# Routing logits taken from attention's own products, token rows stored batch by batch, expert weights loaded into attention's buffers

## The chip, the cores and the metric

The kernel runs on one core of one Trainium2 chip. The metric is device time in microseconds (us) of one execution of the whole program, measured around it; the profile's span lies within that time. Engines are named as in the profile: PE is TensorE's matmul queue (PEld its weight loads), DVE is VectorE, ACT is ScalarE, POOL is GpSimd, SP is SyncE, which only issues DMAs here.

## The reference, cut to what matters

The input x is 8 batches of 512 tokens with 128 features, all in float32. Four residual stages follow one another: attention, a mixture of experts (MoE), an RWKV-like recurrence, and the same MoE with the same weights once more.

```python
x = x + attn_a(layernorm(x))     # 16 heads: causal linear attention and a 64-token sliding window
x = x + ffn(layernorm(x))        # MoE, first pass
x = x + attn_b(layernorm(x))     # recurrence along time
x = x + ffn(layernorm(x))        # MoE, second pass

# attn_a(x): h = rmsnorm(x, norm_w); q, k, v = h @ Wq, h @ Wk, h @ Wv
#   lin, win = the two attentions;  return x + concat([lin, win]) @ Wout
# ffn(x):    logits = x @ router_w + router_b        (128 features -> 8 experts)
#   e = argmax(logits); p = max(softmax(logits))
#   return p * ((silu(a) * g) @ w2[e])   with a, g = split(x @ w1[e])
```

## The kernel before, in words

The program is written engine by engine: each engine has its own instruction queue, run in order, and they meet at semaphores. A stage is a block; at its end all engines meet. `build` (L74) runs five blocks: attention (`build_attention`, L188), first routing (`build_route`, L849), first experts with the recurrence behind them (`build_experts`, L1056), second routing, second experts.

**Attention** works through a list of jobs that `plan` (L136) writes out by hand. All engines walk this same list in the same order and each does its part of a job. Jobs name a bank (slot 0 to 5) of PSUM for their result; PE's `take` (L633) makes PE wait, before it writes a bank, until the reader of the bank's last content has finished. An opening of 12 jobs turns batches 0 and 1 and makes their projections ("proj", one 128x512 product each; ACT copies the first part, L502, and DVE takes the remainder, L585, which frees the bank) and the values of batch 0 ("v", four 128x128 products, L746, copied out by ACT, L509). Ahead of the first unit of batch 0 PE runs 44 dummy products (`AWAKE`, L753). Then each batch b has 16 units, each in two halves (a = 0, 1): 12 linear ones (scores L647, squared by ACT L520, masked by POOL L459) and 4 windowed ones (L661, ACT L524); the products with the values (`unit_sums`, L695) follow three units later. Between the units stand other jobs: "turn" and "proj" of batch b+2, "v" of batch b+1, "norm", "back" and "out" of batch b-1 (transposes, division on DVE L606 to L608, ACT copy L513, then 16 matmuls L819 with Wout and DVE's addition into X, L615), and from unit 8 on "max" of batch b+1 (scores L669 and L676 into banks 4 and 5 both, DVE reduction L618, 1.23 us). The small jobs alternate between banks 4 and 5 (`extra` in `plan`). Behind the last unit of the last batch come its four "norm", two "back" and one "out". SP stores the projections to DRAM and reads them back in the layout of the units (L303 to L348); q, k and k2 of a batch live in buffers of even and odd batches.

**First routing** begins when attention has ended. SP loads the router's weights, stores X as the second half of 4096 rows in DRAM (L900, row 128t + p for tile t, partition p), loads the recurrence's small weights and then all experts' weights (6 MB, L906 and L907). DVE and POOL normalise X again (`normalise_tokens`, L825; `norm_scale`, L841), PE transposes it (L961) and multiplies it with the router's weights (L966), ACT copying the transposes out (L945). DVE adds the bias (L993) and begins a long chain of small steps on [128, 32 x 8] logits: maximum (L994), one-hot, softmax's denominator (L1004, L1005; `pmax` goes into column 128 of `xn`, L1006), counts, positions, and a token list per slot (to L1053). When `pmax` is ready SP stores the normalised tokens with that column (L910). The experts' block starts when DVE's chain and SP's stores are done; POOL then gathers rows by the token list (L1098).

Of the kernel before, what the change touches and what calls it, by code (L numbers as in the profile page):

```python
# [3 lines left out]

# [8 lines left out]
P = 128  # L13
B = 8
# [13 lines left out]
E = 8  # L28
# [45 lines left out]
def build(nc, x_in, norm_w, Wq, Wk, Wv, Wqf, Wkf, Wout, xk_in, xv_in, time_decay, time_first,  # L74
# [6 lines left out]
    with ExitStack() as ctx:  # L81
        def sb(name, shape, dt=F32):
# [9 lines left out]

        tokens = sb("tokens", [P, SLOTS, 2], U32)
        expert = sb("expert", [1, SLOTS], I32)
        pmax = sb("pmax", [P, NT])
        spent = build_attention(nc, x_tiles, norm_w, Wq, Wk, Wv, Wqf, Wkf, Wout, X, ident, identb, mv, rstd, stats, half)
        w1s = sb("w1s", [P, E, 2, FFN])
        w2s = sb("w2s", [P, E, KF, P])
        xn = sb("xn", [P, NT, P + 1])
        mixing = Mixing(nc, ctx, time_decay, time_first, (mix_k, mix_v, mix_r), (Wk_b, Wv_b, Wr_b, Wo_b))  # L100
        build_route(nc, "ffn1", X, xn, ident, mv, rstd, stats, half, router_w, router_b, tokens, expert,
                    pmax, xn_dram["ffn1"], (w1, w2, w1s, w2s), mixing, spent)
        build_experts(nc, "ffn1", ident, w1s, w2s, expert, tokens, xn_dram["ffn1"], x2_dram,
                      (X, x2_dram, xn, ident, mv, rstd, stats, half, mixing))
        build_route(nc, "ffn2", X, xn, ident, mv, rstd, stats, half, router_w, router_b, tokens, expert,
                    pmax, xn_dram["ffn2"])
        build_experts(nc, "ffn2", ident, w1s, w2s, expert, tokens, xn_dram["ffn2"], out_rows)
# [28 lines left out]
def plan():  # L136
# [4 lines left out]
               ("proj", 1, 2, 0), ("v", 0, 0, 0)]  # L141
    jobs = [(*job, k % 6) for k, job in enumerate(opening)]
    side = [4]

    def extra(kind, b, n):
        jobs.append((kind, b, n, 0, side[0]))
        side[0] = 9 - side[0]

    for b in range(B):
        behind, after, ahead = b > 0, b + 1 < B, b + 2 < B  # L150
        for n in range(UNITS):
# [36 lines left out]
def build_attention(nc, x_tiles, norm_w, Wq, Wk, Wv, Wqf, Wkf, Wout, X, ident, identb, mv, rstd, stats, half):  # L188
# [17 lines left out]
    with ExitStack() as ctx:  # L206
# [12 lines left out]
        qs = [sb(f"qs{u}", [P, NP, T], BF16) for u in range(2)]  # L219
        ks = [sb(f"ks{u}", [P, WIN + NP * T], BF16) for u in range(2)]  # L220
        k2s = [sb(f"k2s{u}", [P, NP, T], BF16) for u in range(2)]
        maskq = sb("maskq", [P, NW, P], BF16)
        vpad = [sb(f"vpad{u}", [P, NW, H, 32]) for u in range(2)]
        prob = sb("prob", [P, RP, 2, 1024])
        parts = sb("parts", [P, 2, 3, PARTS, T], BF16)
        rem = sb("rem", [P, 3, T])
# [9 lines left out]
        wo = sb("wo", [P, 2, P])  # L236
# [1302 lines left out]
```

## Time and profile before

| | us |
|---|---|
| median of 3 runs | 860.36 |
| lowest and highest run | 855.78, 861.97 |
| the profiled execution, its own time | 858.89 |
| span of the profile | 856.9 |
| PE busy in the span | 710.3 (83%) |
| DVE busy | 481.6 (56%) |
| ACT busy | 417.1 (49%) |
| POOL busy | 393.9 (46%) |

All times of the profile are counted from the start of the span. The profiled execution took 1.99 us more than its span and lies 1.47 us below the median. Attention fills the span from 0 to 406, the first routing from 406 to 454, the first experts and the recurrence from 454 to 674, the second routing to 722, the second experts the rest.

### The profile page before, as it was taken

Reading aid. Unit: us, or ns where it says so; the run is one execution under the profiler, and the core shown is the slowest. Engines: PE = TensorE matmul, PEld = TensorE weight load, DVE = VectorE, ACT = ScalarE, POOL = GpSimd, SP = SyncE. Lnnn points to the kernel's source line nnn. Section 1 sums busy time; section 2 is a strip of 40 time slices with the busy share of each in tenths; the row PEclk is TensorE's granted clock in tenths of the full one; section 3 lists DMA queues with packets and bytes.
Section 4 is the critical chain, followed back from the end, with each engine's and each line's share of the span. In section 5 each row is a group of like instructions: output and inputs, shape, how many; then the busy total and the mean of one; then the engine's idle time right before and its main releaser. Section 6 shows DMA issues by size and latency. Waiting matters only on the chain. (4 is left out here: it accounts for less than half of the span.)

```text
span 856.9 us, 23507 instructions
## 1 busy us (share of the span) xinstructions
PE 710.3 (83%) x9087; PEld 498.1 (58%) x9087; DVE 481.6 (56%) x1109; ACT 417.1 (49%) x595; POOL 393.9 (46%) x638
## 2 busy tenths in 40 slices
PE   5776999999998989997737999993997472999996
PEld 3332545454545445545726999992443372999995
DVE  6863455555555544523775555552899556455553
ACT  6344577767777767783113333332765111333331
POOL 6566142424242424250404666654686302566644
PEclk9897899999999999999557999996999655999999
DMA  5667443535344433000992222213000416222221
GB/s 163 154 178 179 94 135 78 154 74 134 85 115 119 123 88 74 6 4 3 213 285 56 65 66 64 66 48 107 1 0 1 83 18 118 55 64 65 65 52 24
DMA packets 67243, 74.49 MB, mean 87 GB/s; under 512 B 10812, under 2 KB 59582, under 8 KB 65025
## 3 DMA queue, kind: packets, MB, share of 16 engines
q1 hardware_dynamic: 60896, 58.07, 28.3%
q0 software_dynamic: 6240, 14.93, 6.5%
q8 instruction: 76, 1.25, 0.7%
q14 instruction: 31, 0.25, 0.1%
HBM read 40.63 MB, written 32.80 MB: 86 GB/s over the span
## 5 line engine op out<-in xcount | busy, mean ns | idle before, releaser
L520 ACT ACTIVATE prob<-scores 128x768 f32<-128x768 f32 (+1 forms) x192 | 165.1, 882 | 78.1 <-PE scores L647 76.9
L459 POOL TENSOR_SCALAR_AFFINE_SELECT prob<-prob 128x256 f32<-128x256 f32 x256 | 101.1, 410 | 202.3 <-ACT prob L520 200.6
L1206 PE MATMUL ffn_banks<-ffn_xTs,ffn_w1c 128*128 128x128 f32 x1248 | 156.8, 280 | 1.4 <-DVE ffn_xTs L1175 1.4
L1206 PEld LDWEIGHTS ffn_banks<-ffn_xTs,ffn_w1c 128*128 128x128 f32 x1248 | 149.9, 196 | 1.9 <-issue 1.9
L695 PE MATMUL acc<-prob,vpad 128*32 128x64 f32 (+4 forms) x3072 | 131.0, 300 | 9.6 <-issue 9.6
L1146 ACT ACTIVATE ffn_sa<-ffn_banks 128x512 f32<-128x512 f32 x78 | 46.6, 597 | 159.1 <-PE ffn_banks L1206 159.1
L618 DVE TENSOR_REDUCE mx<-scores 128x8 f32<-128x1024 f32 x64 | 78.4, 1224 | 75.3 <-PE scores L676 75.3
L1098 POOL DMA_INDIRECT ffn_xt<-ffn_xn_dram,tokens x78 | 76.4, 979 | 88.2 <-POOLq L853 32.6
L1217 PE MATMUL ffn_banks<-w2s,ffn_hgT 128*128 x624 | 89.9, 287 | 4.3 <-DVE ffn_hgT L1186 2.0
L1217 PEld LDWEIGHTS ffn_banks<-w2s,ffn_hgT 128*128 128x128 f32 x624 | 75.6, 191 | 22.0 <-issue 22.0
L524 ACT ACTIVATE prob<-scores 128x1024 f32<-128x1024 f32 x64 | 65.1, 1024 | 30.7 <-PE scores L661 29.0
L1186 DVE TENSOR_TENSOR ffn_hgT<-ffn_banks,ffn_sa 128x512 f32<-128x512 f32 x78 | 53.9, 691 | 43.8 <-PE ffn_banks L1206 43.8
L695 PEld LDWEIGHTS acc<-prob,vpad 128*32 128x32 f32 x3072 | 55.8, 110 | 37.1 <-issue 27.6
L647 PE MATMUL scores<-qs,k2s 48*128 48x256 bf16 (+3 forms) x512 | 69.0, 309 | 6.3 <-DVEq L586 2.2
L1158 DVE SCALAR_TENSOR_TENSOR ffn_yo<-ffn_banks,ffn_xt 128x128 f32<-128x128 f32 x78 | 27.5, 352 | 71.4 <-PE ffn_banks L1217 71.4
L1111 POOL DMA_INDIRECT out_dram<-ffn_yo,tokens x39 | 39.6, 1016 | 41.9 <-issue 23.2
L647 PEld LDWEIGHTS scores<-qs,k2s 48*128 48x128 bf16 x512 | 20.2, 94 | 65.1 <-issue 58.1
L1111 POOL DMA_INDIRECT x_dram<-ffn_yo,tokens x39 | 39.3, 1008 | 40.7 <-issue 23.3
L1137 ACT ACTIVATE ffn_w1c<-w1s 128x512 f32 x78 | 48.3, 622 | 9.0 <-PEq L853 8.5
L555 DVE COPY sums_sb<-acc 128x512 f32<-128x512 f32 x32 | 22.1, 690 | 28.1 <-PE acc L695 27.2
L669 PE MATMUL scores<-maskq,identb 64*64 64x512 bf16 x256 | 26.9, 408 | 13.2 <-DMA ks<-parts_dram 6.1
L1168 DVE COPY ffn_w1c<-w1s 128x512 f32 x78 | 32.8, 421 | 2.2 <-PEq L853 1.8
(211 smaller groups left out, 1093.0 us busy)
## 6 DMA issues: line engine op xcount, KB each, us to landing
parts_dram<-parts SPq DMA_DIRECT2D x40, 256.0 KB, 2.9
ks<-parts_dram SPq DMA_DIRECT2D x16, 384.0 KB, 4.6
qs<-parts_dram SPq DMA_DIRECT2D x14, 384.0 KB, 4.5
k2s<-parts_dram SPq DMA_DIRECT2D x14, 384.0 KB, 4.6
parts_dram<-parts SPq DMA_DIRECT2D x40, 128.0 KB, 2.9
ffn_xn_dram<-xn SPq DMA_DIRECT2D x8, 516.0 KB, 9.8
ffn_xn_dram<-X SPq DMA_DIRECT2D x8, 512.0 KB, 9.7
w1s<-in_L_ffn_w_dram SPq DMA_DIRECT2D x8, 512.0 KB, 8.0
```

Of the source, the lines that this page charges most:

```text
L459: sel = nc.gpsimd.affine_select(out=m, in_=m, compare_op=ALU.is_ge, fill=0.0, base=0, pattern=[[0, 2], [1, P]], channel_multiplier=-1)
L520: nc.scalar.activation(prob[:, n % RP, a, :].rearrange("p (h n) -> p h n", h=2)[:, :, 0:w], sc[:, slot:slot + 2, 0:w], ACT.Square, bias=1. ...
L524: nc.scalar.activation(prob[:, n % RP, a, :], wide(slot), ACT.Exp, scale=float(HD) ** -0.5)\
L618: V.tensor_reduce(mx[:, u, :, n, :], sc[:, slot:slot + 2, :].rearrange("p h (w k) -> p h w k", k=P), AX.X, ALU.max, negate=True).then_inc( ...
L647: mm = nc.tensor.matmul(sc[:, slot + hh, col:col + T - P * kc], k2s[u][rows, p, P * kc:P * kc + P], qs[u][rows, p, P * kc:], start=True, s ...
L695: mm = nc.tensor.matmul(acc[32 * g:32 * g + 32, j // 2, col:col + width], vpad[u][:, w, 4 * g + j, :], prob[:, n % RP, a, at[hh]:at[hh] + ...
L1098: nc.gpsimd.indirect_dma_start(out=xt[:, s % R, :], out_offset=None, in_=xn_dram, in_offset=bass.IndirectOffsetOnAxis(ap=tokens[:, s, 0:1] ...
L1111: nc.gpsimd.indirect_dma_start(out=rows_out, out_offset=bass.IndirectOffsetOnAxis(ap=tokens[:, s, 1:2], axis=0), in_=yo[:, s % R, :], in_o ...
L1137: nc.scalar.activation(w1c[:, s % 2, 0, :], w1s[:, bass.ds(e, 1)].rearrange("p e a n -> p (e a) n")[:, 0, :], ACT.Copy).then_inc(wa_s, 1)
L1186: nc.vector.tensor_tensor(hgT[:, s % Q].rearrange("p k n -> p (k n)"), up[:, s % 2, 1, :], sa[:, s % Q, :], ALU.mult).then_inc(hg_s, 1)
L1206: mm = nc.tensor.matmul(up[:, s % 2, a, P * k:P * k + P], w1c[:, s % 2, a, P * k:P * k + P], xT[:, s % R, :], start=True, stop=True)
L1217: mm = nc.tensor.matmul(y_ps[:, s % 2, 0:P], hgT[:, s % Q, k, :], w[:, k, :], start=k == 0, stop=k == KF - 1)
```

## The change

Three things are changed.

1. **Logits from attention.** The router's weights, centred over the features, are put beside Wv as eight more columns (`wv` is [128, 136]); the "v" product then also gives each token's part of the logit that comes from x (it is scaled by `unscale` later). Wout times these columns is put beside Wout (`wo` is [128, 2, 136]), so that "out" gives the attention's part. "out" on DVE adds both, a new job "stat" takes mean and variance of the finished batch, and a new job "xn" scales the logits and writes the normalised tokens. New jobs "rmean", "wturn" and "wlogit" make the extra columns. "v" and "out" now take both banks 4 and 5, as 136 columns of four tiles don't fit one. "rmean" stands last in the opening ahead of "v". The last batch's "back" 0 is put ahead of its "norm" 2 and 3. The first routing then begins at the maximum (L994 of the kernel before); the second keeps its own logits.
2. **Token rows per batch.** Row 32p + t of the DRAM table now belongs to tile t, partition p; each batch's rows (tokens, a zero column, X) are gathered in `rows` in SBUF and stored by SP during attention, one store of 128 contiguous pieces of 4112 bytes. In the first routing only the `pmax` column is stored: 4096 numbers of 4 bytes.
3. **Weights into spent buffers.** The experts' weights lie in a room that attention uses for the even batches' q, k, k2 and values; SP loads them during batch 7, when batch 6 no longer needs that room.

```diff
 # plan()
-               ("proj", 1, 2, 0), ("v", 0, 0, 0)]
+               ("proj", 1, 2, 0), ("rmean", 0, 0, 0)]
     jobs = [(*job, k % 6) for k, job in enumerate(opening)]
+    jobs.append(("v", 0, 0, 0, 4))
...
+    def both_banks(kind, b):
+        jobs.append((kind, b, 0, 0, 4))
...
                 if after:
-                    extra("v", b + 1, 0)
+                    both_banks("v", b + 1)
...
             if n == 7 and behind:
-                extra("out", b - 1, 0)
+                both_banks("out", b - 1)
...
+            if n == 8 and behind:
+                bankless("stat", b - 1)
+            if n == 10 and behind:
+                bankless("xn", b - 1)
+            if n == UNITS - 1 and not after:
+                extra("norm", b, 0)
+                extra("norm", b, 1)
+                extra("back", b, 0)
+            if (b, n) == (0, 12):
+                extra("wturn", 0, 0)
+            if (b, n) == (0, 13):
+                extra("wlogit", 0, 0)
             if n >= 8 and after:
                 jobs.append(("max", b + 1, n - 8, 0, 4))
-    for kind, count in (("norm", 4), ("back", 2), ("out", 1)):
-        for n in range(count):
-            extra(kind, B - 1, n)
+    jobs += [("norm", B - 1, 2, 0, 4), ("norm", B - 1, 3, 0, 5), ("back", B - 1, 1, 0, 0), ("out", B - 1, 0, 0, 2)]
+    bankless("stat", B - 1)
+    bankless("xn", B - 1)
 # build_attention, SP
+            def store_rows(b):
+                sp.wait_ge(rxn_s, b + 1)
+                sp.wait_ge(rcopy_s, b + 1)
+                sp.dma_start(rows_dram.rearrange("(p t) d -> p t d", p=P)[:, b * TPB:b * TPB + TPB, :],
+                             rows[:, b % 2]).then_inc(router.rows[b % 2], 16)
...
                     load_k2(b + 2)
+                    if b:
+                        store_rows(b - 1)
                     sp.wait_ge(exped, scores_read(b, NU - 1, 1))
                     load_q(b + 2)
                     load_k(b + 2)
...
+            sp.wait_ge(parts_s, 3 * B)
+            weights.load(sp)
+            store_rows(B - 2)
+            store_rows(B - 1)
 # POOL
+                if kind == "stat":
+                    part = slice(b * TPB, b * TPB + TPB)
+                    pool.wait_ge(rstat_s, b + 1)
+                    ch.link(nc.gpsimd.tensor_scalar(rstd[:, part], mv[:, part, 1], EPS_LN, None, ALU.add))
+                    nc.gpsimd.tensor_tensor(rstd[:, part], rstd[:, part], half[:, part], ALU.pow).then_inc(rscale_s, 1)
...
+                    nc.gpsimd.tensor_copy(rows[:, b % 2, :, P + 1:], X[:, part, :]).then_inc(rcopy_s, 1)
 # DVE
+                    V.tensor_tensor(X[:, part, :], quarters(slot)[:, :, 0:P], X[:, part, :], ALU.add).then_inc(added, 1)
+                    ch.link(V.tensor_tensor(hr[:, part, :], hr[:, part, :], unscale[:, part].unsqueeze(2).broadcast_to([P, TPB, E]),
+                                            ALU.mult))
+                    V.tensor_tensor(raw[:, u], quarters(slot)[:, :, P:P + E], hr[:, part, :], ALU.add).then_inc(raw_s, 1)
+                if kind == "stat":
+                    dve.wait_ge(added, b + 1)
+                    for t in range(b * TPB, b * TPB + TPB):
+                        st = V.bn_stats(stats[:, t, :], X[:, t, :])
...
+                if kind == "xn":
...
+                    ch.link(V.tensor_tensor(raw[:, u], raw[:, u], rstd[:, part].unsqueeze(2).broadcast_to([P, TPB, E]), ALU.mult))
+                    V.tensor_tensor(router.logit[:, part, :], raw[:, u], router.rb[:].unsqueeze(1).broadcast_to([P, TPB, E]), ALU.add)
...
+                        h = V.tensor_scalar(rows[:, u, t, 0:P], X[:, k, :], mv[:, k, 0:1], rstd[:, k:k + 1], ALU.subtract, ALU.mult)
+                    h.then_inc(rxn_s, 1)
+                if kind == "rmean":
+                    dve.wait_ge(rmean_ps, 1)
+                    dve.wait_ge(router.loaded, 32)
+                    V.tensor_tensor(wv[:, P:], router.rw[:], ps[:, 0:E], ALU.subtract).then_inc(rwc_s, 1)
 # PE
                 if kind == "v":
-                    take(slot, 1, vready, 2 * b + 2)
+                    take(slot, 2, vready, 3 * b + 3)
+                    if b == 0:
+                        pe.wait_ge(rwc_s, 1)
...
                 if kind == "out":
-                    take(slot, 1, added, b + 1)
+                    take(slot, 2, raw_s, b + 1)
 # build_route, SP, where the logits are there already
+                sp.wait_ge(pmax_s, 1)
+                with nc.allow_non_contiguous_dma("one number to a row"):
+                    sp.dma_start(row[:, :, P:P + 1], pmax[:].unsqueeze(2)).then_inc(xn_out, 16)
+                sp.wait_ge(weights.loaded, 32 * E)
+                sp.wait_ge(xn_out, 16)
 # build_route, DVE
-            normalise_tokens(nc, dve, ch, X, xn, stats, mv, rstd, stat_s, scale_s, xn_s)
-            dve.wait_ge(logit_s, B)
...
+            if not scored:
+                normalise_tokens(nc, dve, ch, X, xn, stats, mv, rstd, stat_s, scale_s, xn_s)
+                dve.wait_ge(logit_s, B)
```

## Rows read from the trace of the kernel before

**Rows 1.** Stages: stretch, length; busy PE, PEld, DVE, ACT, POOL; clock, DMA share, GB/s
```profile
120.00:340.00 220.00, 205.01 (x4153) 114.40 (x4152) 116.27 (x198) 159.93 (x197) 80.87 (x201) 1.00 0.44 110
398.00:433.00 35.00, 25.25 (x134) 23.54 (x132) 21.65 (x111) 5.97 (x10) 9.40 (x18) 0.64 0.77 179
```

**Rows 2.** Timeline of attention's end: start, length, engine, line, operation
```profile
399.82 0.42 DVE L608 TENSOR_TENSOR ytok<-scores,rden 128x256 f32<-128x256 f32 x1
...
402.28 0.63 PE L809 MATMUL scores<-ident,ytok 128*128 128x128 f32 x4 [0.32 <-DVE ytok L608]
...
403.59 2.05 PE L819 MATMUL scores<-wo,yT 128*128 128x128 f32 x16 [0.69 <-ACT yT L513]
405.68 0.69 DVE L615 TENSOR_TENSOR X<-scores,X 128x512 f32<-128x512 f32 x1 [3.55 <-PE scores L819]
...
406.73 1.64 DVE L67 BATCH_NORM_STATS2 stats<-X 128x6 f32<-128x128 f32 x8
```

**Rows 3.** Timeline of the first routing, from its logits on
```profile
433.70 0.42 DVE L994 TENSOR_REDUCE ffn_best<-ffn_logit 128x32 f32<-128x256 f32 x1
...
437.81 6.55 SPq L910 DMA_DIRECT2D ffn_xn_dram<-xn  x4
...
453.23 0.20 DVE L1053 SCALAR_TENSOR_TENSOR tokens<-ffn_found,ffn_low 128x39 uint32<-128x39 f32 x1
```

**Rows 4.** Timeline of the opening, up to the first unit's scores
```profile
19.31 1.12 PE L746 MATMUL scores<-wv,hT 128*128 128x128 f32 x8
...
20.27 9.66 PE L753 MATMUL acc<-identb 128*128 128x512 bf16 x44
...
30.82 0.39 PE L647 MATMUL scores<-qs,k2s 48*128 48x512 bf16 x2 [0.89 <-DMA qs<-parts_dram]
...
37.97 0.64 DVE L539 BATCH_NORM_AGGREGATE mv<-stats 128x2 f32<-128x6 f32 x8
```

**Rows 5.** Timeline of batch 0: first max, the turn of the maxima, batch 1's first max
```profile
44.93 0.41 PE L669 MATMUL scores<-maskq,identb 64*64 64x512 bf16 x4
...
62.53 0.27 PE L794 MATMUL scores<-ident,mx 128*64 128x128 f32 x1
...
70.20 0.64 PE L669 MATMUL scores<-maskq,identb 64*64 64x512 bf16 x4 [6.07 <-DMA ks<-parts_dram]
```

**Rows 6.** Timeline around "v" of a middle batch
```profile
154.81 1.10 PE L741 MATMUL scores<-hT,wkp 128*128 128x512 f32 x2 [0.32 <-DVE ytok L608]
...
155.75 1.13 PE L746 MATMUL scores<-wv,hT 128*128 128x128 f32 x8
...
156.57 0.69 DVE L585 TENSOR_TENSOR rem<-scores,parts 128x512 f32<-128x512 f32 x1 [0.96 <-ACT parts L502]
...
156.82 0.34 PE L647 MATMUL scores<-qs,k2s 48*128 48x256 bf16 x4
```

**Rows 7.** Timeline of the same batch, units 8 and 9: first two "max"
```profile
165.81 0.41 PE L669 MATMUL scores<-maskq,identb 64*64 64x512 bf16 x4
...
166.49 1.23 DVE L618 TENSOR_REDUCE mx<-scores 128x8 f32<-128x1024 f32 x1 [0.19 <-PE scores L676]
...
168.05 0.41 PE L669 MATMUL scores<-maskq,identb 64*64 64x512 bf16 x4
```

**Rows 8.** Timeline: operations of the kinds that the new jobs add
```profile
3.57 0.87 DVE L536 BATCH_NORM_STATS2 stats<-X 128x6 f32<-128x128 f32 x4 [3.57 <-DMA X<-in_L_attn_a_x_dram]
...
8.96 1.02 POOL L410 TENSOR_TENSOR hs<-t,half 128x4 f32<-128x4 f32 x1
...
180.70 1.11 DVE L548 TENSOR_SCALAR hn<-X,mv,hs 128x128 f32<-128x128 f32 x4
...
361.72 0.45 SPq L341 DMA_DIRECT2D negmax_dram<-nm  x1
```

**Rows 9.** DMA queue in 696 to 722: packets, MB, share of 16 engines
```profile
q1 hardware_dynamic: 4160, 2.11, 44.9%
```

**Rows 10.** Waits of PE in 90 to 397: total us, times, longest
```profile
PE acc L695 <- issue: 7.9, 10, 1.9
```

More of the change, by code:

```diff
@@ L3 @@
 from contextlib import ExitStack
+import itertools
 F32 = mybir.dt.float32
@@ L106, in build, with __init__, sb, load @@
                     pmax, xn_dram["ffn2"])
-        build_experts(nc, "ffn2", ident, w1s, w2s, expert, tokens, xn_dram["ffn2"], out_rows)
+        build_experts(nc, "ffn2", ident, weights.w1s, weights.w2s, expert, tokens, xn_dram["ffn2"], out_rows)
+class Router:
+    def __init__(self, nc, ctx, router_w, router_b):
+        def sb(n, shape):
+            return ctx.enter_context(nc.sbuf_tensor(f"router_{n}", shape, F32))
+        self.rw, self.rb, self.logit = sb("rw", [P, E]), sb("rb", [P, E]), sb("logit", [P, NT, E])
+        self.loaded = ctx.enter_context(nc.semaphore("router_loaded"))
+        self.rows = [ctx.enter_context(nc.semaphore(f"token_rows{u}")) for u in range(2)]
+        self.router_w, self.router_b = router_w, router_b
+    def load(self, sp):
+        sp.dma_start(self.rw[:], self.router_w).then_inc(self.loaded, 16)
+        sp.dma_start(self.rb[:], self.router_b.partition_broadcast(P)).then_inc(self.loaded, 16)
@@ new lines, with __init__, load @@
+class ExpertWeights:
+    def __init__(self, nc, ctx, w1, w2):
+        W1, W2 = E * 2 * FFN, E * KF * P
+        self.room = ctx.enter_context(nc.sbuf_tensor("weights_room", [P, W1 + W2], F32))
+        self.w1s = self.room[:, 0:W1].rearrange("p (e a n) -> p e a n", e=E, a=2)
+        self.w2s = self.room[:, W1:].rearrange("p (e k n) -> p e k n", e=E, k=KF)
+        self.loaded = ctx.enter_context(nc.semaphore("weights_loaded"))
+        self.w1, self.w2 = w1, w2
+    def load(self, sp):
+        for e in range(E):
+            sp.dma_start(self.w1s[:, e, :, :].rearrange("p a n -> p (a n)"), self.w1[e]).then_inc(self.loaded, 16)
+            sp.dma_start(self.w2s[:, e, :, :], self.w2[e].rearrange("(k p) n -> p k n", p=P)).then_inc(self.loaded, 16)
@@ L358, in _ @@
                 load_x(g)
+            router.load(sp)
             for y in range(2):
@@ L743, in _ @@
                 if kind == "v":
-                    take(slot, 1, vready, 2 * b + 2)
+                    take(slot, 2, vready, 3 * b + 3)
+                    if b == 0:
+                        pe.wait_ge(rwc_s, 1)
                     for t in range(TPB):
-                        mm = nc.tensor.matmul(sc[:, slot, P * t:P * t + P], hT[:, u, WIN + P * t:WIN + P * t + P], wv[:],
+                        mm = nc.tensor.matmul(quarters(slot)[:, t, 0:P + E], hT[:, u, WIN + P * t:WIN + P * t + P], wv[:],
                                               start=True, stop=True)
                     mm.then_inc(v_s, 1)
+                if kind == "rmean":
+                    take(slot, 1, rwc_s, 1)
+                    pe.wait_ge(const_s, 1)
+                    pe.wait_ge(router.loaded, 32)
+                    nc.tensor.matmul(sc[:, slot, 0:E], mean[:], router.rw[:], start=True, stop=True).then_inc(rmean_ps, 1)
+                if kind == "wturn":
+                    take(slot, 1, woT_s, 2)
+                    pe.wait_ge(wo_s, 8 * 16)
+                    for k in range(2):
+                        tr = nc.tensor.transpose(sc[:, slot, P * k:P * k + P], wo[:, k, 0:P], ident[:])
+                    tr.then_inc(woT_ps, 1)
+                if kind == "wlogit":
+                    take(slot, 1, wlogit_s, 1)
+                    pe.wait_ge(woT_s, 2)
+                    for k, src in enumerate((feat, wkpT)):
+                        mm = nc.tensor.matmul(sc[:, slot, E * k:E * k + E], src[:], wv[:, P:], start=True, stop=True)
+                    mm.then_inc(wlogit_ps, 1)
                 if kind == "unit":
@@ L933, in _ @@
                                allow_small_or_imprecise_dtypes=True).then_inc(const_s, 1)
[L934 to L936 removed]
+            if scored:
                 nc.clear_and_free_semaphores(spent)
+            else:
+                for q in range(LN):
+                    norm_scale(nc, pool, ch, mv, rstd, half, q, stat_s, scale_s)
         @block.scalar
         def _(act):
[L941 removed]
+            for b in range(0 if scored else B):
                 act.wait_ge(tr_s, b + 1)
@@ L953, in _ @@
         def _(pe):
-            pe.wait_ge(r_in, 32)
-            for b in range(B + 1):
+            for b in range(0 if scored else B + 1):
                 if b < B:
```

175 lines of the change are left out of this document (111 added, 64 removed).

## The prediction

> **What bounds the kernel now.** I read the windows first, one per stage, then the timeline at the seams. In the middle of attention PE is busy 205 of 220 us at the full clock (1.00, the 2.4 GHz level), with ACT at 160, DVE at 116 and POOL at 81 [rows 1]: there PE sets the pace, and whatever makes PE stand still is lost. From 398 to 433 no engine sets it alone: PE, the busiest, has 25 of 35 us at a clock of 0.64 [rows 1]; it is a relay through DVE, POOL, PE and ACT, so shortening the chain pays there. The timeline of the seam shows the chain: the last "out" ends at 405.64, DVE's addition at 406.37, the next block's first operation comes at 406.73 [rows 2], and the maximum of the logits, with which the changed routing starts, at 433.70 [rows 3]. From there to the token list at 453.43 DVE's chain takes 19.7 us [rows 3], which the change leaves alone. So the change takes up to 27.3 us (433.70 - 406.37) out of a relay and pays with work and waits in attention. The question is what PE has to wait for.
>
> **What is gained at the seam.** The 27.3 us don't go whole.
> - New work behind the last addition: two products and sums on 32 numbers per lane, which no row shows; I take 0.2 us each, half of the 0.42 that 256 numbers take [rows 2]. Then 4 statistics (0.87) and 4 aggregates (half of the 0.64 for eight [rows 4]); POOL's power 1.02 [rows 8] with a small operation ahead, 0.4; two small steps on DVE, 0.4; four normalisations 1.11 [rows 8]; SP's issue 0.45 [rows 8]; the meeting of the engines 0.36 (406.37 to 406.73 [rows 2]). With 0.1 at each of four hand-overs that is 0.4 + 0.87 + 0.32 + 1.42 + 0.4 + 1.11 + 0.45 + 0.36 + 0.4 = 5.7 us. POOL's copy of X lies beside the four normalisations.
> - The tail's new order. Before, PE turned "norm" 2 and 3 early, and DVE went from one norm to the next without a gap: "norm" 1 ends at 400.24 (first row), and "norm" 3 at about 402.1, 0.32 + a hand-over ahead of 402.28 [rows 2]. Now PE's queue holds "back" 0 ahead of "norm" 2, and "back" 0 waits for "norm" 1. Counting the alternation of banks through all the jobs (76 of them), "back" 0 gets bank 4, and "norm" 2 is written into bank 4 as well: it also waits for ACT's copy. So "norm" 2 starts on PE at 400.3 + 0.63 + 0.7 + 0.1 = 401.7 (0.63 for four transposes, 0.69 the gap for ACT's copy [rows 2]); 0.63 later DVE has it, and two norms of 0.95 follow: 404.25 instead of 402.15. That is 2.1 us more.
>
> Gain: 27.3 - 5.7 - 2.1 = 19.5 us. Bounds: 21.6, if the new order costs nothing, and 17.
>
> **What attention pays.**
> 1. *The opening.* The extra columns of `wv` come from "rmean", which DVE does last in the opening, after the statistics of the last X group: they end at 38.61 (37.97 + 0.64 [rows 4]). "v" of batch 0 now waits for it. Before, it ran at 19.31, and the 44 dummy products ran from 20.27 to 29.93 in the shadow of the DMA for which the first unit waited until 30.82 [rows 4]. In PE's queue the dummies and the first unit stand behind "v". So all of it moves: 38.8, then "v" at the lower clock after 19 us of idling (twice 1.12, 2.2 us), the dummies 9.7 us and some 0.9 for those at the lower clock: the first unit starts at 51.6, 20.8 us late. How much comes back? From first unit to first "max" it took 14.1 us (30.82 to 44.93 [rows 4, 5]), part of it waiting for DVE's backlog, which lies behind us by then; I take 12. The eight "max" with their reductions take 17.6 (to 62.53 [rows 5]), a ping-pong of PE and DVE that stays. That makes 81.2. Batch 1's first "max" came at 70.20, after PE had waited 6.07 us for the keys [rows 5], so it had been ready at 64.13, 1.6 us after 62.53. Now 82.8, and the keys are there: 12.6 us late. About 1.5 come back, as PE no longer idles there (matmuls at 70.20 took 0.64 instead of 0.41 [rows 5, 7]). Cost 11 us; bounds 5 (a faster first batch and the first batch's other waits) and 16.
> 2. *"v" in both banks.* "v" follows "proj" 2, which has just filled one of banks 4 and 5. Before, it used the other one and ran at 155.75, and the next unit at 156.82. Now it waits until DVE has taken the remainder: 156.57 + 0.69 + 0.07 = 157.33 [rows 6]. PE stands 1.6 us. Batches 1 to 5 have this "proj" (8.0 us; batch 0 is in item 1); in batch 6 it waits for a "norm" only, 0.5. Cost 8.5, bounds 4 and 10.
> 3. *"stat" and "xn" ahead of a "max".* DVE's "stat" (0.87 + 0.32 + 0.06) comes before the reduction of the first "max", which started at 166.49, 0.19 after the preceding copy. Now it starts at 167.55 and ends at 168.78; the second "max" needs its banks at 168.05 [rows 7] and waits 0.8. "xn" (two small steps and 1.11: 1.5 us) comes ahead of the third reduction; the pace of "max" is 2.05 us and DVE then has 1.23 + 1.5 to do, so the fourth waits 0.6. Six batches have both: 8.4 us. Bounds 0 and 11.
> 4. *Eight more columns.* Two passes of 512 columns take 1.10, eight of 128 take 1.13 [rows 6]: (0.55 - 0.14)/384 = 1.07 ns for a column. 8 columns in 24 passes (8 of "v", 16 of "out") and 8 batches: 1.6 us. Bounds 0 and 3.
> 5. *"wturn", "wlogit"*, once: the "max" behind each needs the bank that ACT or DVE must empty first; 2 us, by the same count as in item 2 (1.5 behind ACT's queue, 0.5 behind DVE's). Bounds 0 and 4.
> 6. *The weights' 6 MB* now come in batch 7. PE has stood 7.9 us for its own instructions ("issue") in attention [rows 10], in batches with bulk transfers. I take 1.5; bounds 0 and 5.
>
> Hidden, as I see it: POOL's part of "stat" holds up its masks by some 3 us, which are due three units later; SP's row stores, two pieces of work per batch at 0.45 each, fall behind loads that have slack; the second routing has the same chain. What stands in SP's queue behind a row store is the load of q, needed only by the next batch's "max". If that cover goes, the delay is the store's own time, under 2 us a batch.
>
> **The sum.** 11 + 8.5 + 8.4 + 1.6 + 2 + 1.5 = 33.0 paid, 19.5 gained: 13.5 slower. Against the profiled execution, 858.89, that is 872.4; its time is 1.5 below the median of the three runs, so I say 872.
>
> **The single numbers.** The `pmax` column goes out as 4096 pieces of 4 bytes. No row shows such pieces. The nearest: in the second routing 4160 packets, nearly all of 516 bytes, kept the 16 DMA engines busy for 44.9% of 26 us, 11.7 us [rows 9]. The cover is from 437.81, when the column is ready, to 453.43: 15.6 us [rows 3]. If a small piece costs what a 516-byte one does, it lands 3 to 4 us early and costs nothing, and that is what I take; the lower end is nothing as well. If each piece is handled twice, 23.4 us and the landing, some 9 us stick out.
> The Trainium skill, page "DMA: Bandwidth & Descriptors", bears on that: under "Rules for kernel authors" it says that a strided last dimension becomes one descriptor per element, and under "Specifications" that below 512 bytes the engine reads, modifies and writes. By that rule the doubled price is the likelier one; no run here shows such a transfer yet.
>
> **The rivals.**
> - *PE isn't the pace-maker it seems* (faster). What PE loses at a stop it finds again where it would have waited for a DMA or for instructions. For it: the 6.07 us wait [rows 5] and the 7.9 us of "issue" [rows 10]. Against: 205 of 220 us busy [rows 1], and items 2 and 3 come in stretches without such waits. It decides if the first "max" of batch 1 comes by about 72. Then items 1 to 3 cost nothing: 858.9 - 19.5 + 1.6 + 2 + 1.5 = 844.5. Chance 0.10.
> - *Half the stops are absorbed* (no change): item 1 at 7 and half of items 2 and 3: 858.9 - 19.5 + 7 + 8.5 + 5.1 = 860. For it: several small hand-overs decide each stop. Against: the stop at "v" is fixed by three rows in order. Chance 0.25.
> - *The column's small pieces end last* (slower still): forecast plus 9, 881. For it: the packets' time doesn't scale with bytes. Against: the cover of 15.6 us. Chance 0.12.
> - *The forecast*: 872, its own range 865 to 880, chance 0.53.
>
> Slower by over 1%: 0.50 of the forecast and the third rival, 0.62; within 1%: the second and the forecast's low edge, 0.28; faster by over 1%: 0.10. A measurement of this kernel tells about 1% from no change. The range for 8 in 10 leaves out the first rival and the far end of the third: 857 to 884.
>
> **What would show it.** First unit's scores at 51 to 52 instead of 30.8, with PE idle from about 20 to 39 behind "rmean"; batch 1's first "max" at 79 to 84; a PE gap of about 1.6 us ahead of each "v" behind a "proj", with DVE's remainder as releaser; gaps of 0.8 and 0.6 ahead of the second and fourth "max"; from the last addition to the maximum 5.7 us; attention's end (the last addition) near 406.4 + 33 + 2. Were the first unit to start near 31, or the gaps to be missing while the time is still up, the forecast would be wrong in its reasons. Were the experts to start only when the `pmax` store has landed, more than a microsecond after the token list, the third rival holds.

## The result, and the profile after

The changed kernel takes 885.03 us (median of 4 runs, 884.76 to 891.99) against 860.75 for the kernel before: a ratio of 1.0338, 95% interval 1.0291 to 1.0385. It is slower, as forecast, but by 24.3 us, nearly twice the 13.5 us of the sum, and 1 us beyond the range. The profiled execution took 885.08, its span 883.3.

I cut both traces at four marks: the first "out", the seventh "out", the end of the last sums, the end of the last "out". The rows are the windows of the three stretches between them (columns as in [rows 1]), first before, then after.

```profile
118.81:375.26 256.45, 239.78 (x4937) 133.76 (x4935) 133.57 (x226) 188.57 (x231) 94.96 (x236) 1.00 0.39 97
375.26:397.62 22.36, 19.32 (x539) 12.09 (x538) 2.77 (x4) 15.00 (x18) 7.22 (x18) 1.00 0.01 3
397.62:405.64 8.02, 5.59 (x41) 4.33 (x40) 4.19 (x13) 1.19 (x2) 0.00 (x0) 1.00 0.01 3
```
```profile
133.71:413.50 279.79, 245.03 (x4934) 135.83 (x4934) 149.64 (x322) 189.41 (x236) 105.25 (x254) 0.98 0.40 108
413.50:439.51 26.01, 20.93 (x539) 12.70 (x538) 6.61 (x20) 15.12 (x18) 8.88 (x21) 0.93 0.49 168
439.51:452.56 13.05, 8.72 (x40) 7.15 (x40) 4.28 (x13) 1.19 (x2) 0.00 (x0) 0.64 0.01 2
```

Read the lengths first: the first "out" comes 14.9 us late (133.71 - 118.81), the batches take 23.3 more, the last one 3.7, the tail 5.0. That is 46.9 where the forecast had 35. Then read PE's busy time and the clock: nearly the same products (eight more columns in "v" and "out") keep PE busy for 5.2 us more in the batches, 1.6 more in the last one and 3.1 more in the tail, and the granted clock, 1.00 before in all three, is 0.98, 0.93 and 0.64. The forecast had no such term behind the opening.

The opening and batch 0 in the timeline after (against [rows 4, 5]):

```profile
37.83 0.64 DVE L649 BATCH_NORM_AGGREGATE mv<-stats 128x2 f32<-128x6 f32 x8
38.39 0.13 DVE L756 TENSOR_TENSOR wv<-router_rw,scores 128x8 f32<-128x8 f32 x1
...
38.67 2.15 PE L892 MATMUL scores<-wv,hT 128*128 128x136 f32 x8 [18.95 <-DVE wv L756]
40.61 11.28 PE L916 MATMUL acc<-identb 128*128 128x512 bf16 x44
51.83 0.61 PE L791 MATMUL scores<-weights_room 48*128 48x512 bf16 x4
...
61.48 2.15 PE L892 MATMUL scores<-wv,hT 128*128 128x136 f32 x8 [2.88 <-DVEq L696]
...
85.39 0.41 PE L813 MATMUL scores<-maskq,identb 64*64 64x512 bf16 x4 [0.79 <-DVE nm L711]
```

The chain is the forecast one, each step to within 0.7 us: DVE's aggregates, "rmean", "v", dummies, first unit at 51.83 (forecast 51.6). But batch 1's first "max" is 15.2 us late, not 11 to 12.6: "v" of batch 1 stands 2.88 us for both banks (0.80 for one bank before) and then runs at the lower clock (2.15 us, 1.13 before). With these 3.1 us in it, the stretch from first unit to first "max" took its 14.1 us again instead of the 12 that I took.

"v" in batch 2 and the first "max" of batch 1 (against [rows 6, 7]):

```profile
173.45 1.10 PE L885 MATMUL scores<-hT,wkp 128*128 128x512 f32 x2 [0.32 <-DVE ytok L718]
...
175.21 0.69 DVE L695 TENSOR_TENSOR weights_room<-scores,parts 128x512 f32<-128x512 f32 x1 [0.97 <-ACT parts L607]
...
176.43 1.66 PE L892 MATMUL scores<-wv,hT 128*128 128x136 f32 x8 [1.88 <-DVEq L696]
```
```profile
137.51 0.41 PE L813 MATMUL scores<-maskq,identb 64*64 64x512 bf16 x4 [0.38 <-issue]
...
138.43 0.38 DVE L736 BATCH_NORM_AGGREGATE mv<-stats 128x2 f32<-128x6 f32 x4
138.73 1.19 DVE L762 TENSOR_REDUCE mx<-scores 128x8 f32<-128x1024 f32 x1
...
140.07 0.41 PE L813 MATMUL scores<-maskq,identb 64*64 64x512 bf16 x4 [0.28 <-DVE mx L762]
...
144.78 0.41 PE L813 MATMUL scores<-maskq,identb 64*64 64x512 bf16 x4 [0.69 <-DVE mx L762]
```

"v" waits 1.6 to 1.9 us for DVE's remainder, as forecast. Behind two of these five stops it also runs slowly: 1.75 us in batch 1 and 1.66 in batch 2, 1.17 in the next three. "stat" stands ahead of the first reduction, and the second and fourth "max" wait: 0.28 and 0.69 us here, where the forecast had 0.8 and 0.6.

The waits of PE between the first and the seventh "out", of before those called "issue", of after the largest: total us, times, longest.

```profile
PE acc L695 <- issue: 7.4, 9, 1.9
...
PE scores L647 <- issue: 0.8, 1, 0.8
PE scores L661 <- issue: 0.8, 2, 0.4
PE scores L676 <- issue: 0.7, 2, 0.5
PE scores L656 <- issue: 0.6, 1, 0.6
PE scores L669 <- issue: 0.2, 1, 0.2
```
```profile
PE scores L892 <- DVEq L696: 6.9, 4, 1.9
PE scores L813 <- DVE mx L762: 6.0, 12, 0.7
PE acc L839 <- issue: 5.5, 9, 1.2
PE scores L805 <- issue: 5.2, 4, 2.8
PE scores L800 <- issue: 2.2, 2, 1.2
PE scores L813 <- issue: 2.1, 6, 0.4
...
PE scores L791 <- issue: 1.3, 2, 1.1
```

The first two rows after are the stops at "v" and at "max". "issue" is time in which PE waited for nothing else that the profile shows; the trace lets it be read as waiting for PE's own instructions (see the shifted runs below). It is 10.5 us before and 16.3 after. The 7.9 us that the forecast took from [rows 10] were one of several such rows, which came to 12.7 in that window.

The tail and the seam (against [rows 2, 3]):

```profile
439.43 1.09 PE L965 MATMUL scores<-ident,sums_sb 128*128 128x128 f32 x8
442.17 0.66 PE L972 MATMUL scores<-ident,ytok 128*128 128x128 f32 x4 [1.65 <-DVE ytok L718]
443.61 1.94 PE L965 MATMUL scores<-ident,sums_sb 128*128 128x128 f32 x8 [0.78 <-ACT yT L623]
446.76 1.12 PE L972 MATMUL scores<-ident,ytok 128*128 128x128 f32 x4 [1.22 <-DVE ytok L718]
448.57 3.99 PE L982 MATMUL scores<-wo,yT 128*128 128x136 f32 x16 [0.69 <-ACT yT L623]
```
```profile
452.60 0.69 DVE L726 TENSOR_TENSOR X<-scores,X 128x512 f32<-128x512 f32 x1 [5.89 <-PE scores L982]
...
458.96 0.42 DVE L1157 TENSOR_REDUCE ffn_best<-router_logit 128x32 f32<-128x256 f32 x1
...
463.29 0.58 SPq L1069 DMA_DIRECT2D ffn_xn_dram<-pmax  x1
...
479.73 1.49 POOL L1266 DMA_INDIRECT ffn_xt<-ffn_xn_dram,tokens  x1 [18.97 <-POOLq L1017]
```

In the tail the first pair of "norm" still takes 1.09 us, the second 1.94; "out" takes 3.99 instead of 2.05, the price at the lower level (1.2 GHz). From the last addition (453.29) to the maximum it is 5.67 us; the forecast said 5.7. The DMA issues of this stretch (KB, us to landing) have the single numbers of `pmax`:

```profile
ffn_xn_dram<-pmax SPq DMA_DIRECT2D x1, 16.0 KB, 7.1
```

They landed 7.1 us after their issue, about 9 us ahead of the experts' first gather at 479.73. The third rival did not happen.

### The profile page after: what moved, and what is told of

The parts are those of the page before. It is cut to its first block and busy times, and to the rows that moved or that the text cites. A ratio compares the mean times of both kernels' runs of the same rounds, so it can differ in the third digit from the quotient of the medians.

```text
span 883.3 us, 23407 instructions
## 1 busy us (share of the span) xinstructions
PE 703.0 (80%) x8999; PEld 486.4 (55%) x8999; DVE 486.9 (55%) x1141; ACT 413.8 (47%) x597; POOL 402.3 (46%) x664
## 5 line engine op out<-in xcount | busy, mean ns | idle before, releaser
L1385 PE MATMUL ffn_banks<-weights_room,ffn_hgT 128*128 x624 | 90.0, 287 | 5.2 <-DVE ffn_hgT L1354 2.1
L1385 PEld LDWEIGHTS ffn_banks<-weights_room,ffn_hgT 128*128 128x128 f32 x624 | 75.6, 191 | 23.0 <-issue 22.9
L839 PE MATMUL acc<-prob,weights_room 128*32 128x64 f32 (+4 forms) x1536 | 67.1, 304 | 3.1 <-issue 3.1
L839 PE MATMUL acc<-prob,vpad 128*32 128x64 f32 (+4 forms) x1536 | 64.8, 298 | 4.7 <-issue 4.6
L1305 ACT ACTIVATE ffn_w1c<-weights_room 128x512 f32 x78 | 48.3, 622 | 8.8 <-PEq L1017 8.5
L726 DVE TENSOR_TENSOR X<-scores,X 128x512 f32<-128x512 f32 x8 | 5.5, 691 | 65.0 <-PE scores L982 65.0
L839 PEld LDWEIGHTS acc<-prob,vpad 128*32 128x32 f32 x1536 | 27.6, 110 | 18.3 <-issue 13.8
L839 PEld LDWEIGHTS acc<-prob,weights_room 128*32 128x32 f32 x1536 | 28.0, 111 | 17.6 <-issue 12.8
L892 PE MATMUL scores<-wv,hT 128*128 128x136 f32 x64 | 12.4, 352 | 30.7 <-DVE wv L756 18.9
```

What stands on the lines that cost most here:

```text
L839: mm = nc.tensor.matmul(acc[32 * g:32 * g + 32, j // 2, col:col + width], vpad[u][:, w, 4 * g + j, :], prob[:, n % RP, a, at[hh]:at[hh] + ...
L1305: nc.scalar.activation(w1c[:, s % 2, 0, :], w1s[:, bass.ds(e, 1)].rearrange("p e a n -> p (e a) n")[:, 0, :], ACT.Copy).then_inc(wa_s, 1)
L1385: mm = nc.tensor.matmul(y_ps[:, s % 2, 0:P], hgT[:, s % Q, k, :], w[:, k, :], start=k == 0, stop=k == KF - 1)
```

## The experiments

Each edit starts from the changed kernel, unless it says otherwise. The times, and of each profiled execution the marks used above (the ratio is to runs of the kernel before in the same session, whose medians went from 860.75 to 863.14 in this table):

| run | median us | ratio to before (95%) | first unit | batch 1's first max | first out | first to seventh out | to the last sums | tail |
|---|---|---|---|---|---|---|---|---|
| before | 860.75 | 1 | 30.82 | 70.20 | 118.81 | 256.5 | 22.4 | 8.0 |
| after | 885.03 | 1.0338 (1.0291-1.0385) | 51.83 | 85.39 | 133.71 | 279.8 | 26.0 | 13.1 |
| e1 | 876.36 | 1.0166 (1.0082-1.0251) | 30.78 | 77.40 | 124.06 | 285.2 | 25.9 | 13.5 |
| e2 | 875.15 | 1.0138 (1.0047-1.0229) | 50.83 | 88.50 | 134.59 | 272.5 | 26.3 | 13.5 |
| e3 | 881.78 | 1.0237 (1.0148-1.0326) | 51.95 | 85.51 | 134.10 | 275.4 | 27.8 | 13.6 |
| e4 | 884.68 | 1.0256 (1.0166-1.0345) | 52.44 | 86.03 | 139.78 | 286.0 | 24.9 | 8.1 |
| e5 | 889.83 | 1.0312 (1.0261-1.0363) | 51.92 | 87.98 | 136.44 | 284.8 | 23.4 | 13.5 |
| e6 | 850.81 | 0.9871 (0.9843-0.9899) | 30.75 | 74.41 | 118.99 | 264.9 | 24.7 | 10.1 |
| e9, after again | 886.89 | 1.0287 (1.0241-1.0332) | 51.89 | 87.90 | 136.59 | 280.2 | 25.1 | 13.5 |
| e10, before again | 866.52 (one run) | | 31.27 | 68.64 | 119.02 | 260.6 | 22.7 | 8.5 |

A single execution wanders: runs of the kernel before went from 852.36 to 868.04, and kernels with the batches of the changed one took 284.8 to 286.0 from first to seventh "out" in e1, e4 and e5, and 279.3 in e13, where its own two executions took 279.8 and 280.2. So differences under some 5 us in a whole stretch prove little; a wait that vanishes from its row does.

**The opening (e1).**
```diff
-("proj",0,2), ("proj",1,0), ("proj",1,1), ("proj",1,2), ("rmean",0,0)] ... ("v",0)
+("proj",0,2), ("rmean",0,0), ("proj",1,0), ("proj",1,1), ("proj",1,2)]
+            if n == 0 and not behind:
+                both_banks("v", 0)
...
+                        pool.wait_ge(masked_s, masks(0, 0))
```


> The router's mean is worked out ahead of the second projections, DVE takes it ahead of the last X group's statistics, and batch 0's v stands behind the first unit; all else is as after the change. If the opening's delay is what attention pays first (theory): the first unit's scores at 31 to 33 instead of 51.8, batch 1's first max at 71 to 74 instead of 85.4, and the time 12 to 14 us under that of the change, about 872. Rival, DVE's backlog in the opening bounds the first batch anyway: batch 1's first max at 78 or later, and 880.

The first unit came at 30.78 and batch 1's first "max" at 77.40, between theory and rival: 8.0 of the 15.2 us came back at that mark, 9.7 at the first "out", 8.7 in the median. What stays is in part "v" in both banks: of the first two batches' "v" one waited 3.63 and the other 2.23 us for DVE, and both ran at the lower clock (2.15 us). PE as a whole was busy 34.8 us from first unit to that mark at a clock of 0.60, against 23.8 at 0.83 before.

**"v" behind unit 6 (e2); "stat" behind "out", "xn" in unit 12 (e3).**
```diff
             if n == (4 if behind else 2):
...
-                if after:
+                if after and not behind:
                     both_banks("v", b + 1)
...
+            if n == 6 and behind and after:
+                both_banks("v", b + 1)
...
-                        pool.wait_ge(masked_s, masks(b - 1, 2 if b == 1 else 4))
+                        pool.wait_ge(masked_s, masks(b - 1, 2 if b == 1 else 6))
```


> In batches 1 to 6 the v that takes both banks comes after unit 6 instead of right behind proj 2 in unit 4. Theory, PE's stop there is lost time: the gaps of 1.6 to 1.9 us ahead of v fall under 0.4, and the time falls by 8 to 9 us, to about 876. Rival, the stop only moves, because out in unit 7 then waits for ACT's copies of v: a new gap of over 1 us ahead of out, and not more than 3 us less, 882 or more.

```diff
                 both_banks("out", b - 1)
+                bankless("stat", b - 1)
...
-            if n == 8 and behind:
-                bankless("stat", b - 1)
-            if n == 10 and behind:
+            if n == 12 and behind:
```


> stat comes right behind out in unit 7 and xn in unit 12, instead of in units 8 and 10 ahead of max. Theory, DVE's work between the reductions holds PE up: the gaps of 0.3 and 0.7 us ahead of the second and fourth max go, the first max comes 3.5 us after out's start instead of 3.8, and six batches together give 6 us, to about 879. Rival, the reductions set the pace whatever stands between them, and xn holds up the max of units 12 and 13 in the same way: 0 to 2 us less.

In e2 the row of "v" waiting for DVE (6.9 us) is gone and no new one stands ahead of "out"; the median is 9.9 us lower. "v" took 1.19 us in every batch from batch 1 on, and the granted clock from first to third "out" was 1.00, where the changed kernel had 0.97 between the first two. The rows from first to second "out", the changed kernel's first, then e2's:

```profile
133.71:184.61 50.90, 43.16 (x827) 23.56 (x828) 26.99 (x58) 32.46 (x42) 17.80 (x43) 0.97 0.43 115
```
```profile
134.59:180.00 45.41, 41.29 (x829) 22.94 (x828) 27.25 (x58) 32.58 (x42) 18.34 (x43) 1.00 0.47 121
```

So the stop cost its length and, in some batches, the clock: the same products took 1.9 us more here. All the traces bear that out. In the eight whose "v" stops in batches 1 to 5, the clock was 0.50 to 0.73 in the 6 us from "v"'s start behind 16 of 40 stops; in the seven whose "v" there doesn't stop it was 1.00 behind all 35. But e2 did not gain that clock as a whole: from first to seventh "out" its PE was busy 244.6 us at 0.98 (245.0 at 0.98 in the changed kernel), as the clock fell behind stalls of "issue" instead (1.96 to 2.64 us).

In e3 the row of "max" waiting for DVE fell from 6.0 to 0.3, the median by 3.3 only. The 2.1 us of "issue" ahead of the first "max" stayed (2.2), so "stat" was not their cause.

**The tail (e4, e13).** e4 has the order of before; e13 keeps the new order and fills PE's waits with products that nothing reads.
```diff
-                extra("norm", b, 0); extra("norm", b, 1); extra("back", b, 0)
+                jobs.extend(("norm", b, k, 0, (4, 5, 0, 1)[k]) for k in range(4))
...
-    jobs += [("norm", B - 1, 2, 0, 4), ("norm", B - 1, 3, 0, 5), ("back", B - 1, 1, 0, 0), ("out", B - 1, 0, 0, 2)]
+    jobs += [("back", B - 1, 0, 0, 2), ("back", B - 1, 1, 0, 3), ("out", B - 1, 0, 0, 4)]
```


> The last batch's tail in the order of before (four norm, two back, out), each in a bank of its own. From the last sums (439.5) to out's end (452.6) it took 13.1 us after the change and 8.0 before. Theory, the new order makes PE wait twice more, and in these waits the clock falls: 9 to 10 us, and the time 3 to 4 less, about 881.5. Rival, the order costs nothing by itself and the clock falls in any case: 12 us or more, and less than 1 us of difference in the time.

```diff
                 extra("norm", b, 1)
+                jobs.append(("warm", b, 6, 0, 1))
                 extra("back", b, 0)
+                jobs.append(("warm", b, 3, 0, 1))
...
+                if kind == "warm":
+                    pe.wait_ge(*free[slot])
+                    for k in range(n):
+                        nc.tensor.matmul(sc[:, slot, :], identb[:], identb[:].unsqueeze(1).broadcast_to([P, TPB, P]),
+                                         start=True, stop=True)
```
Five more stand ahead of the second "back" and three ahead of "out".

> The changed kernel with 17 products more, of which nothing is read: 6 ahead of the first back, 3 ahead of the third norm, 5 ahead of the second back, 3 ahead of out, in PE's waits of the last batch's tail, all into a bank that is free by then. The order of the steps stays. Theory, of the 5.0 us that the tail grew, 2.1 are the order and the rest the granted clock, which fell in PE's waits: with the waits filled, out takes 2.1 us instead of 3.99, and the tail 10 to 11 us instead of 13.1 to 13.5. Rival, the clock falls all the same, or the products come in the way of the steps: 13 us or more.

e4's tail took 8.07 us, as before the change. The median did not show it (884.68 us); the profiled execution, 890.46, took 6 us longer from first to seventh "out". e13's timeline:

```profile
437.42 1.09 PE L973 MATMUL scores<-ident,sums_sb 128*128 128x128 f32 x8
438.35 1.46 PE L893 MATMUL scores<-identb 128*128 128x512 bf16 x6
440.15 0.66 PE L980 MATMUL scores<-ident,ytok 128*128 128x128 f32 x4 [0.35 <-DVE ytok L721]
...
441.59 1.06 PE L973 MATMUL scores<-ident,sums_sb 128*128 128x128 f32 x8
...
444.29 0.66 PE L980 MATMUL scores<-ident,ytok 128*128 128x128 f32 x4 [0.56 <-DVE ytok L721]
...
445.63 2.12 PE L990 MATMUL scores<-wo,yT 128*128 128x136 f32 x16
```
and its windows (PE alone):
```profile
437.49:447.75 10.26, 9.18 (x57) 1.00 0.01 2
```

The same steps in the same order at clock 1.00: 10.26 us. So of the 5.0 us the order has 2.2 (10.26 - 8.02; forecast 2.1), and the clock the other 2.8. The clock does not fall in the new order alone, though: without the added products the new order's tails had 0.52 to 0.72 and took 12.1 to 13.6 us, and the old order's went from 1.00 and 8.0 us (before, e8) to 0.80 and 8.5 in e10 and 0.75 and 10.1 in e6, whose "out" again took 3.99. The median, 886.63 with runs from 879.13 to 888.65 (ratio 1.0336, 1.0261 to 1.0411), does not tell 3 us.

**The weights (e5, e12).** e5 loads them once the last sums are done; e12 is e6 without this edit.

```diff
-            weights.load(sp)
             store_rows(B - 2)
+            sp.wait_ge(pv_s, unit_no(B - 1, NU - 1) + 1)
+            weights.load(sp)
             store_rows(B - 1)
```


> The experts' weights are loaded once the last sums are done, not in batch 7. Theory, their 6 MB keep PE's instructions back: the stall of about 2 us for instructions some 13 us behind batch 7's start (2.05 at 426.2 after the change) goes, the stretch from the seventh out to the last sums falls from 26.0 to 24 us, and the time by about 2 us, to 883; the weights still land before the experts ask for them. Rival, these stalls lie at fixed places of PE's program whatever the DMA queues carry: the same stall, and no difference.

> The four edits without the fifth: the experts' weights are loaded in batch 7, as in the changed kernel. Theory, their transfers hold back PE's instructions: a stall of about 2 us some 13 us behind batch 7's start, the stretch from the seventh out to the last sums about 2 us longer than the 24.7 of the five edits, and the time 1 to 3 us more. Rival, no difference in either.

In e5 the stall of 2.05 us is gone, that stretch has a clock of 1.00, and it took 23.4 us; but the time went the other way, 889.83 instead of the 883 expected. And e12, with a stall of 1.28 us 12.6 us behind batch 7's start, took 25.0 there against e6's 24.7, with 853.43 us (ratio 0.9903, 0.9866 to 0.9940) against 850.81, intervals that overlap. The price lies between nothing and 2.6 us; 1.5 was inside, and the time can't tell more.

**PE's program shifted (e7, e8).**
```diff
                     take(slot, 1, feat_s, 1)
+                    for _ in range(128):
+                        pe.sem_inc(pe_go, 1)
```


> The changed kernel with 128 semaphore instructions more at the head of PE's program, where PE waits 6.7 us for DVE: every later instruction of PE stands 128 places further on. Theory, PE's stalls for instructions come where a block of its program is fetched while a bulk transfer runs, so their places are a matter of where the blocks begin: the stalls of over 0.6 us come at other units than in the changed kernel, and their sum moves from 23 us by 4 or more, and the time with it. Rival, the transfers alone set them: the same units, 22 to 25 us, 885.

> The kernel before with the same 128 instructions at the head of PE's program. Theory, the 17 us of stalls for instructions in the kernel before are no property of its work but of where its blocks begin: with the shift 20 to 25 us, and the time 3 to 8 us more. Rival, the work sets them: 16 to 18 us and the time within 2 us of before.

The times, 900.01 (ratio 1.0445, 1.0406 to 1.0483) and 878.39 (1.0174, 1.0134 to 1.0214), say little about stalls: the 128 instructions were not hidden, PE's first product came at 20.40 in e7. The places of the stalls did move. Between first unit and last "out", 13 of the changed kernel's 15 stalls of "issue" over 0.6 us came again in e9 (below; the same kernel, nothing edited) ahead of the same product, and 8 of the 12 of the kernel before in e10; none of these places has such a stall in e7 or e8. So the places belong to the program. The longest after is this one, with products at the lower clock behind it, and beside it the queue of instructions from 294.45 to 294.55 (packets, MB, share of 16 engines):

```profile
297.37 0.40 PE L805 MATMUL scores<-weights_room 51*128 51x64 bf16 x8 [2.84 <-issue]
```
```profile
q8 instruction: 1, 0.02, 89.8%
```

That packet, 16384 bytes of instructions, started at 294.49, as PE ran dry, and ended at 295.93; PE went on 1.44 us later. The other stalls end in the same way: in seven traces (before, after, e6 to e10) each of the 103 stalls over 0.6 us ended 1.2 to 1.9 us behind the end of a packet of 16384 bytes on this queue; of all instants of the changed kernel's attention, only 10% lie so close behind one.

The sums do not settle the expectations. From first to seventh "out": before 10.5, again 11.9, shifted 15.8; after 16.3, again 18.0, shifted 16.0. From first unit to last sums: before 16.7, again 20.9, shifted 23.4; after 22.9, again 25.1, shifted 25.6. Theory's 20 to 25 for the kernel before is met with the shift, but also without it, in e10; for the changed one the sum did not move by 4.

**All five (e6), and with two "norm" early (e11).**

> All five edits together (opening, v later, stat and xn, tail's order, weights behind the last sums). If what the single ones gave adds up (8.7 + 9.9 + 3.3 from the times, 5.0 for the tail from its trace, 2 for the weights): 885 less 29, 856, that is 0.5% under the kernel before. Rival, a stop of PE is partly time in which its instructions arrive, so that taking all stops away brings longer stalls for instructions: 862 or more, and over 25 us of such stalls between the first unit and the last sums.

e11's edit, here against e6:

```diff
+            if n == UNITS - 1 and not after:
+                jobs.extend(("norm", b, k, 0, 4 + k) for k in range(2))
             jobs.append(("unit", b, n, 1, 2))
...
-                jobs.extend(("norm", b, k, 0, (4, 5, 0, 1)[k]) for k in range(4))
+                jobs.append(("back", b, 0, 0, 4))
+                jobs.extend(("norm", b, k, 0, (0, 0, 5, 0)[k]) for k in (2, 3))
...
-    jobs += [("back", B - 1, 0, 0, 2), ("back", B - 1, 1, 0, 3), ("out", B - 1, 0, 0, 4)]
+    jobs += [("back", B - 1, 1, 0, 1), ("out", B - 1, 0, 0, 2)]
```


> All five edits, and the last batch's first two norm ahead of its last unit, so that PE and DVE do them beside the last sums. Theory, the tail is a relay of which half can go under the sums: from the last sums to out's end 7 to 8 us instead of 10.1, and the time 2 to 3 us under that of the five edits. Rival, the last sums then come as much later: no difference.

e6 beats both kernels: 850.81 us, 1.3% under before, and 5 us better than theory's 856. Not absorbed, then, though the stalls are as long as the rival said, 25.4 us from first unit to last sums (17.6 from first to seventh "out"). e11's tail fell to 8.7 us (7 to 8 expected), the time did not: 854.79 (0.9897, 0.9862 to 0.9932).

**Both kernels again (e9, e10).**

> The changed kernel once more, nothing edited, on the same chip as the other three. It gives the spread of one profiled execution: from the first out to the seventh it took 279.8 us, and 284.8 to 286.0 in three kernels whose batches are the same. Theory, stalls for instructions and the drops of the clock behind them vary from one execution to the next: 277 to 287 us, and 883 to 892 in time. Rival, the edits of those kernels moved these stretches: 279 to 281.

> The kernel before once more, nothing edited: from the first out to the seventh 256.5 us in the execution shown, 262.8 with PE's program shifted. Theory, the shift added to these stretches: 255 to 258 here. Rival, it was the spread of single executions: 259 to 263.

e9's stretch fits the rival, but lies in theory's range too; e10's fits the rival alone. The execution of before on which the forecast rests was a little quick, 1.9 us under its median (858.89), and the one in e10 slow, 4.3 above that of its session (866.52). Between e9's profiled execution, 886.10, and e10 lie 19.6 us, between the two first ones 26.2, between the medians 24.3.

## Why the forecast was right in sign and short in size

The terms against the two executions first shown:

- *Seam.* 5.7 forecast, 5.67 measured.
- *Opening, "wturn" and "wlogit", up to the first "out".* 11 + 2 + 1.6 (one "v") + 0.2 = 14.8 forecast, 14.9 measured, which is luck. The opening itself was 15.2 late at batch 1's first "max" instead of 11, so the step "I take 12" failed. From there on the changed kernel did wait (1.6 for "v", 1.6 for the two jobs), but the kernel before lost 4.1 us to "issue" in that stretch (84.08 and 95.91) at a clock of 0.86, and the changed one 2.2 at 0.93. Between e9 and e10 the same mark is 17.6 us late.
- *"v" and "max" in the batches.* 6.9 and 8.4 forecast; rows of 6.9 (and 0.4 in batch 6) and of 6.0 + 2.1. e2 and e3 took 6.9 and 5.7 of it away. Right in size, but the 2.1 of "issue" made up the sum without being "stat"'s, whose own 0.8 a batch measured 0.3.
- *Columns.* 1.2 for six batches forecast; "v" takes 1.17 instead of 1.13 us and "out" 2.12 instead of 2.05: 0.7.
- *Batches, not in the sum.* 7 us of 23.3. PE is 5.2 us busier, 4.5 of it beyond the columns, at clock 0.98: 1.9 lie between the first two "out", behind the stop at "v" of batch 2, and 2.7 between the fourth and fifth, behind the 2.84 us of "issue" (44.1 us busy, 41.4 in the stretch before). "issue" is up by 5.8, 3.7 beyond the 2.1 above; about 1 us of other waits went. The stalls are not shown to belong to the change's work: the shift alone gave the kernel before 5.3 (3.9 against e10). Between e9 and e10 the stretch grew by 19.6 instead of 23.3, still 3 us more than the terms, with PE 1.2 busier and "issue" up by 6.1.
- *Last batch.* 1.5 forecast; 3.7, and 2.4 between e9 and e10 (25.09 - 22.65). Part of it is the clock again, 0.93 in the one and 1.00 in e9.
- *Tail.* 2.1 forecast for the order, 2.2 shown by e13; the 2.8 of the clock were missing. The tail grew by 5.0 between e9 and e10 too.

The step that failed is the way in which the sum was made: each stop of PE was priced at its own length, at the full clock on either side, and PE's stalls for its instructions were left as they were. That the clock falls while PE idles stood in the opening's term (2.2 us for "v" behind 19 us of waiting) and nowhere else. The runs show in its place a tail of 5.0 instead of 2.1, the 2.8 being the clock (e13); a clock that fell behind 16 of 40 stops at "v", 1.9 us of PE's time at the one above; and stalls that sit at other places in the changed program and took 6 us more in both pairs of traces (5.8 and 6.1, of which 2.1 stand in "stat"'s place). Against the two first executions the sum is 12.7 us short: about 7 in the batches, 3 in the tail, 2 in the last batch, 1 behind attention. The absorbed stops of the second rival showed only in batch 0. The rival of a PE that isn't the pace-maker fell with the first "max" at 85.39, where it asked for 72.

The forecast weighed a rule of the Trainium skill, page "DMA: Bandwidth & Descriptors", section "Specifications", under which pieces below 512 bytes are read, modified and written. The trace decides against the doubled price of 23.4 us: 7.1 us from issue to landing, and 7.0 to 7.9 in the other kernels here. The packets themselves took 27.2% of 463.29 to 471, 2.1 us of the 16 engines' time, so the forecast's own 11.7, taken from [rows 9], was too high by far as well.

The stalls of "issue" end shortly behind packets of 16384 bytes of instructions, at places fixed by the program. The Trainium skill's page "Runtime: NRT & Kernel Launch", section "Instruction fetch mechanics", says that an engine's program is refilled in 16 KiB blocks of 256 instructions, the crossing being mostly hidden. The blocks agree with the trace; hidden they were not all, with 10.5 to 19.9 us of stalls from first to seventh "out" in the runs here.

What stays open: why the clock fell behind 16 of 40 like stops and not behind the others, and why some blocks of the program come late and others not.

## What to carry to other kernels

A wait put in the queue of the engine that sets the pace costs its length, and may cost the clock of the work behind it: look up the granted clock of each stretch, in the tail above all, before a relay is made one hand-over longer. Work moved into the shadow of the busy engine is free only if no bank, and no operation ahead of a hand-over, is shared: here the same work, placed where banks were free (with the tail's old order and the weights loaded later), turned 2.9 to 3.4% of loss into 1.3% of gain. And profile the kernel before twice: 4 us of the gap between two traces was the spread of one.

## What the runs showed of the hardware

- 128 semaphore increments at the head of PE's program moved its first product from 6.73 to 20.40 us: 0.11 to 0.16 us each (13.7/128 to 20.4/128, as part of it lay in the wait for DVE).
- 4096 pieces of 4 bytes landed 7.0 to 7.9 us after their issue and were 2.1 us of 16 engines' time (27.2% of 7.71 us), while 4160 packets nearly all of 516 bytes were 11.7.
- Each of 103 stalls of PE over 0.6 us that the profile calls "issue" ended 1.2 to 1.9 us behind the end of a packet of 16384 bytes on the queue "q8 instruction"; 13 of 15 came at the same product in a second execution, none with the program shifted by 128 instructions.
- Behind 16 of 40 stops of 1.6 to 1.9 us in a stream that kept PE busy otherwise, "v" and what followed it up to 6 us from its start ran at a granted clock of 0.50 to 0.73; without the stop it was 1.00 in 35 of 35.
- 17 products that nothing reads, in the tail's waits, kept the granted clock at 1.00 (0.52 to 0.72 without) and made "out" 2.12 instead of 3.99 us.
